# A gated delta layer restaged: silu before the next tap, P and A by blocks of four chunks, substitution on 16 rows

## What was changed

- First block: silu of tile f-1 runs ahead of the tap of tile f on ScalarE, and the gates' projections stand ahead of the turning of a tile, by the list `GATES`.
- P and A: the mask and the subtraction leave VectorE. GpSimd masks the broadcast sums, and ScalarE takes the subtraction as the bias of its exponential, one chunk at a time. TensorE makes P and A by blocks of four chunks of one head, and the turned features are kept by ScalarE and VectorE by turns.
- Substitution: both groups run on VectorE, on the two 16-row halves of each 32x32 block at once, with 32x32 transposes by VectorE in place of the transfers through DRAM. Two further products per batch on TensorE (`x16`, `y16`) complete the 32-row blocks.
- Merges: products read the turned blocks where they lie, `W` is made for four heads side by side, and the last batch goes in two halves.
- `keep_busy` adds products of TensorE whose results nobody reads. The output weights are loaded in the block of the walk, and the norm at the end uses the tile `TT`. The masked value is -1e30.

Core of the diff:

```diff
+    def keep_busy(pe, bank_of, n):
+        for _ in range(n):
+            pe.matmul(psum[:, bank_of, :], ident[:], XNT[:, 0, 0:HALF], start=True, stop=True)
...
+            flat = {name: [sbm(f"{name}_{n}", [P, BLOCK + T32]) for n in range(NG)] for name in ("minus_a_blocks", "t_blocks")}
+            MA, TB = ([a[:, 0:BLOCK].rearrange("p (i t) -> p i t", t=T32) for a in flat[name]]
+                      for name in ("minus_a_blocks", "t_blocks"))
+            outer = sbm("outer_products", [P, 2 * (T16 // 2) ** 2])
+            high_half = sbm("rows_from_16", [P, 1])
+            AD = [sbm("diagonal_blocks", [P, T32, T32]),
+                  core.arena[:, EA_ARENA:EA_ARENA + T32 * T32].rearrange("p (c n) -> p c n", n=T32)]
...
+            def compact_diagonals(act, pair):
+                n, s = slot_of(2 * NT * pair)
+                for q in range(4):
+                    act.activation(AD[n][group(q), s:s + 2 * NT, :], EA[group(q), 2 * NT * pair:2 * NT * (pair + 1), group(q)],
+                                   ACT.Copy).then_inc(compact[n], 1)
+            def lay_a_blocks(dve, n):
+                dve.transpose(MA[n].rearrange("p j t -> p t j"), AD[n][:].rearrange("p c t -> p t c")).then_inc(laid[n], 1)
+            def turn_t_blocks(dve, n):
+                dve.transpose(AD[n][:].rearrange("p c j -> p j c"), TB[n].rearrange("p t j -> p j t")
+                              ).then_inc(t_turned[n], 1)
+                dve.transpose(MA[n].rearrange("p c t -> p t c"), TB[n]).then_inc(t_turned[n], 1)
+            def turn_rows(dve, n):
+                dve.transpose(MA[n].rearrange("p c t -> p (c t)"), AD[n][:].rearrange("p c j -> p (c j)")
+                              ).then_inc(t_turned[n], 1)
+            def diagonal(a):
+                return a[:].rearrange("p (d r) -> p d r", d=2)[:, :, 0:T16 * T32].rearrange("p d (t j) -> p d t j", j=T32)
+            def substitute(dve, n, steps):
+                step = swept[n]
+                a, t = diagonal(flat["minus_a_blocks"][n]), diagonal(flat["t_blocks"][n])
+                if 0 in steps:
+                    dve.wait_ge(t_eye, 16 * NG)
+                    dve.wait_ge(laid[n], 1)
+                for i in steps:
+                    rows, cols = T16 - 1 - i, i + 1
+                    prod = outer[:, 0:2 * rows * cols].rearrange("p (d t j) -> p d t j", d=2, j=cols)
                     if i:
-                        eng.wait_ge(step, 2 * i)
-                    eng.tensor_tensor(prod, MA[n][:, i, i + 1:].unsqueeze(2).broadcast_to([blocks, rows, cols]),
-                                      TB[n][:, i, 0:cols].unsqueeze(1).broadcast_to([blocks, rows, cols]),
+                        dve.wait_ge(step, 2 * i)
+                    dve.tensor_tensor(prod, a[:, :, i, i + 1:T16].unsqueeze(3).broadcast_to([P, 2, rows, cols]),
+                                      t[:, :, i, 0:cols].unsqueeze(2).broadcast_to([P, 2, rows, cols]),
                                       ALU.mult).then_inc(step, 1)
-                    eng.wait_ge(step, 2 * i + 1)
-                    eng.tensor_tensor(TB[n][:, i + 1:, 0:cols], TB[n][:, i + 1:, 0:cols], prod,
+                    dve.wait_ge(step, 2 * i + 1)
+                    dve.tensor_tensor(t[:, :, i + 1:, 0:cols], t[:, :, i + 1:, 0:cols], prod,
                                       ALU.add).then_inc(step, 1)
-                eng.wait_ge(step, 2 * (T32 - 1))
-                eng.tensor_copy(MA[n][:], TB[n][:].rearrange("p t j -> p j t")).then_inc(step, 1)
-            def load_a_blocks(sp, n):
-                for q in range(4):
-                    sp.dma_start(a_scratch[n][q].rearrange("c j t -> j c t"), EA[group(q), chunks_of(n), group(q)]
-                                 ).then_inc(a_written[n], 16)
-                sp.wait_ge(a_written[n], 64)
-                sp.dma_start(MA[n][:].rearrange("p j t -> p (j t)"), a_scratch[n].rearrange("q c j t -> (q c) (j t)")
-                             ).then_inc(a_loaded[n], 16)
-            def store_t_blocks(sp, n):
-                sp.wait_ge(swept[n], 2 * T32 - 1)
-                for i, o in enumerate((MA, TB)):
-                    sp.dma_start(t_scratch[n][i].rearrange("q c j t -> (q c) (j t)"),
-                                 o[n][:].rearrange("p j t -> p (j t)")).then_inc(t_written[n], 16)
+                if T16 - 2 in steps:
+                    dve.wait_ge(step, 2 * (T16 - 1))
...
                             for f in range(NF + 1):
+                                if f >= 1:
+                                    act.wait_ge(conv, (TAPS - 1) * f)
+                                    act.activation(Y[:, f - 1, :], Y[:, f - 1, :], ACT.Silu).then_inc(silu, 1)
                                 if f < NF:
                                     act.wait_ge(proj, f + 1)
                                     act.activation(Y[:, f, :], psum[:, 2 * (f % 2):2 * (f % 2) + 2, :
                                                                     ].rearrange("p a n -> p (a n)"),
                                                    ACT.Copy, scale=cw[:, f, TAPS - 1:TAPS]).then_inc(tapped, 1)
+                                for t in GATES[f]:
+                                    gate(t)
                                 if f >= 1:
-                                    act.wait_ge(conv, (TAPS - 1) * f)
-                                    act.activation(Y[:, f - 1, :], Y[:, f - 1, :], ACT.Silu).then_inc(silu, 1)
                                     for half in range(NH2):
                                         n = 2 * (f - 1) + half
                                         act.wait_ge(turned, n + 1)
                                         act.activation(YT[:, 4 * half:4 * half + 4, (f - 1) * P:f * P],
                                                        psum[:, 4 + n % 2, :].rearrange("p (t n) -> p t n", t=4),
                                                        ACT.Copy).then_inc(kept, 1)
-                                gate(f)
-                            for t in range(NF + 1, NT):
-                                gate(t)
...
+                                sp.dma_start(flat["t_blocks"][n][:, 0:BLOCK],
+                                             d["eye"].rearrange("(a n) -> a n", a=1).broadcast_to([P, T32 * T32])
...
+                            pe.wait_ge(ch, 16)
+                            keep_busy(pe, 7, 6)
...
+                            act.activation(table[:], core.eps[:], ACT.Exp)
...
-                        pool.tensor_scalar(mask[:], tri[:], -MASKED, MASKED, ALU.mult, ALU.add).then_inc(masked, 1)
+                        pool.memset(AD[1][:, GCH[1]:, :], 0.0)
+                        for n, b in enumerate(blocks):
+                            pool.wait_ge(g_spread[b[0]], 16)
+                            own = EA[:, of(b)]
+                            pool.affine_select(out=own, in_=own, compare_op=ALU.is_ge, fill=MASKED, base=0,
+                                               pattern=[[0, 4], [1, P]], channel_multiplier=-1).then_inc(e_masked, 1)
...
-                            f, half = pairs[n][0][0] // 4, pairs[n][0][1]
-                            pe.wait_ge(kept, EACH * (2 * f + half + 1))
-                            if n >= 1:
-                                pe.wait_ge(a_done, 2 * n - 1)
+                            h, half = blocks[n]
+                            f, rows = h // 4, slice(32 * (h % 4), 32 * (h % 4) + 32)
+                            for odd in range(2):
+                                pe.wait_ge(kept[odd], (EACH * (2 * f + half + 1) + 1 - odd) // 2)
+                            if n >= 3:
+                                pe.wait_ge(a_done, n - 2)
+                            if n in (0, 2, 4):
+                                keep_busy(pe, 2 + 2 * (n % 3), 1)
                             for j in range(4):
                                 cols = slice((4 * half + j) * P, (4 * half + j + 1) * P)
-                                for i, (h, _) in enumerate(pairs[n]):
-                                    rows = slice(32 * (h % 4), 32 * (h % 4) + 32)
-                                    last = pe.matmul(slot(2 * n + i)[:, j // 2, j % 2], KNT[rows, f, cols],
-                                                     QKT[rows, :, f, cols], start=True, stop=True)
-                                    if j == 3:
-                                        last.then_inc(pa_in, 1)
+                                last = pe.matmul(slot(n)[:, j // 2, j % 2], KNT[rows, f, cols], QKT[rows, :, f, cols],
+                                                 start=True, stop=True)
+                                if j == 3:
+                                    last.then_inc(pa_in, 1)
+                                if j % 2 and j // 2 < len(TURNS_IN[n]):
+                                    turn(TURNS_IN[n][j // 2])
                         for n in range(EACH):
+                            if n == 2:
+                                keep_busy(pe, 2, 1)
```

(291 more changed lines are left out.)

159 lines of the change are left out of this document (59 added, 100 removed).

## What the kernel has to compute

```python
def short_conv(x, w):
    K = w.shape[1]
    xp = jnp.pad(x, ((0, 0), (K - 1, 0), (0, 0)))
    y = sum((xp[:, i:i + x.shape[1], :] * w[:, i] for i in range(K)))
    return jax.nn.silu(y)
...
def _step(S, xs):
    qt, kt, vt, gt, bt = xs
    S = S * jnp.exp(gt)[..., None, None]
    pred = jnp.einsum('bhk,bhkv->bhv', kt, S)
    delta = (vt - pred) * bt[..., None]
    S = S + jnp.einsum('bhk,bhv->bhkv', kt, delta)
    return (S, jnp.einsum('bhk,bhkv->bhv', qt, S))
...
q = short_conv(hidden_states @ Wq, conv_wq).reshape(b, t, NUM_HEADS, HEAD_K)
k = short_conv(hidden_states @ Wk, conv_wk).reshape(b, t, NUM_HEADS, HEAD_K)
v = short_conv(hidden_states @ Wv, conv_wv).reshape(b, t, NUM_HEADS, HEAD_V)
beta = jax.nn.sigmoid(hidden_states @ Wb)
g = -jnp.exp(A_log) * jax.nn.softplus(hidden_states @ Wa + dt_bias)
o = gated_delta_rule(q, k, v, g, beta)
gate = (hidden_states @ Wg).reshape(b, t, NUM_HEADS, HEAD_V)
o = o * jax.lax.rsqrt(jnp.mean(o * o, -1, keepdims=True) + EPS) * norm_weight
o = o * jax.nn.silu(gate)
return o.reshape(b, t, VALUE_DIM) @ Wo
...
x = x + _L0_attn_a_ref(_layernorm(x, axis=-1), ...)
x = x + _L0_ffn_ref(_layernorm(x, axis=-1), ...)
x = x + _L0_attn_b_ref(_layernorm(x, axis=-1), ...)
x = x + _L0_ffn_ref(_layernorm(x, axis=-1), ...)
x = x + _L1_attn_a_ref(_layernorm(x, axis=-1), ...)
x = x + _L1_ffn_ref(_layernorm(x, axis=-1), ...)
x = x + _L1_attn_b_ref(_layernorm(x, axis=-1), ...)
x = x + _L1_ffn_ref(_layernorm(x, axis=-1), ...)
```

## The kernel as it stood

| | us |
|---|---|
| median of 3 runs | 1550.88 |
| lowest, highest | 1550.71, 1554.65 |
| the profiled execution's own time | 1545.75 |
| its span in the profile | 1544.0 |

### Its profile

The page is one execution under the profiler, slowest core; times in us unless marked ns, Lnnn a source line. Parts: engine busy times, 40 slices in busy tenths (PEclk is TensorE's granted clock), DMA queues, the critical chain, the costliest instruction groups (busy, mean ns, idle before and its releaser), DMA issues. The chain is left out here.

```text
span 1544.0 us, 31244 instructions
## 1 busy us (share of the span) xinstructions
PE 1339.6 (87%) x12873; PEld 752.5 (49%) x12881; DVE 919.0 (60%) x2164; ACT 681.9 (44%) x987; POOL 305.8 (20%) x394
## 2 busy tenths in 40 slices
PE   7999997987150998899999989999789999989999
PEld 3355544553130877363555545436235555555436
DVE  3899965744886246665999935433445555535431
ACT  5578786634250223644777762111334444442110
POOL 4340440001308000006100000110333434210110
PEclk9999998998665599998999998999679999998999
DMA  3222200000312100003222030000300000000000
GB/s 89 59 42 62 61 2 32 1 12 0 103 41 51 28 5 1 14 1 64 38 37 40 13 100 0 1 9 0 62 10 16 14 16 14 9 1 1 0 0 28
DMA packets 51808, 41.64 MB, mean 27 GB/s; under 512 B 26498, under 2 KB 41971, under 8 KB 51667
## 3 DMA queue, kind: packets, MB, share of 16 engines
q1 hardware_dynamic: 51666, 39.65, 11.9%
HBM read 20.33 MB, written 3.43 MB: 15 GB/s over the span
## 5 line engine op out<-in xcount | busy, mean ns | idle before, releaser
L586 DVE TENSOR_REDUCE row_max_pieces<-psum 128x1 f32<-128x512 f32 (+3 forms) x672 | 407.2, 647 | 125.0 <-PE psum L481 122.6
L685 ACT ACTIVATE probs<-psum 128x1024 f32<-128x1024 f32 (+7 forms) x384 | 343.8, 900 | 219.8 <-PE psum L481 219.4
L535 PE MATMUL psum<-probs,v_ones 128*32 128x256 f32 (+1 forms) x2688 | 239.3, 377 | 8.6 <-POOL probs L470 4.2
L481 PE MATMUL psum<-q_all,k_head 97*32 97x512 f32 (+3 forms) x1536 | 193.8, 497 | 3.5 <-issue 3.5
L481 PE MATMUL psum<-k_stack,q_stack 96*32 96x512 bf16 x2048 | 162.6, 387 | 5.5 <-DVE row_max_pieces L586 3.3
L481 PE MATMUL psum<-q_stack,k_stack 97*32 97x512 bf16 x2048 | 160.8, 385 | 0.0
L535 PEld LDWEIGHTS psum<-probs,v_ones 128*32 128x32 f32 x2688 | 88.6, 109 | 85.1 <-POOL probs L470 21.2
L481 PE MATMUL psum<-k_head_bf,q_all_bf 80*32 80x512 bf16 (+3 forms) x768 | 96.6, 349 | 5.2 <-POOL q_all_bf L2314 3.7
L481 PEld LDWEIGHTS psum<-q_all,k_head 97*32 97x32 f32 x1536 | 79.2, 110 | 34.9 <-issue 9.3
L481 PEld LDWEIGHTS psum<-k_stack,q_stack 96*32 96x32 bf16 x2048 | 58.2, 97 | 71.9 <-DVE row_max_pieces L586 20.4
L481 PEld LDWEIGHTS psum<-q_stack,k_stack 97*32 97x32 bf16 x2048 | 59.5, 97 | 50.7 <-issue 3.8
(11 more groups left out here) (324 smaller groups left out, 2096.0 us busy)
## 6 DMA issues: line engine op xcount, KB each, us to landing
q_stack<-arena SPq DMA_DIRECT2D x32, 96.0 KB, 2.7
k_stack<-arena SPq DMA_DIRECT2D x32, 96.0 KB, 2.7
arena<-gd_g_sums SPq DMA_DIRECT2D x6, 512.0 KB, 5.9
q_stack<-arena SPq DMA_DIRECT2D x32, 64.0 KB, 2.3
k_stack<-arena SPq DMA_DIRECT2D x32, 64.0 KB, 2.3
x_tokens<-in_x SPq DMA_DIRECT2D x4, 256.0 KB, 4.2
k_stack<-arena SPq DMA_DIRECT2D x32, 32.0 KB, 2.3
q_stack<-arena SPq DMA_DIRECT2D x32, 32.0 KB, 2.0
```

Of the source, the lines that this page charges most:

```text
L481: last = pe.matmul(o[j:j + 32], by[:, j:j + 32], rows, **flags)
L535: last = pe.matmul(psum[32 * g:32 * g + VW, PVB, a - g * D:D], V[:, c, h, :], pr[:, n % PB, a:(g + 1) * D], start=(c == 0), stop=(c == (2 ...
L586: last = dve.reduce_max(mx[:, h % 2, qt, i:i + 1], o[:, 0:plain], AX.X)
L685: act.activation(pr[:, n % PB, q_from(c):], psum[:, 2 * (n % 2):2 * (n % 2) + 2, :].rearrange("p a n -> p (a n)")[:, q_from(c):], ACT.Exp, ...
```

## Forecast, written ahead of the run

The prediction took the gated delta layer to be bound by chains of short waits, not one engine; savings of 11 (first block), 13 (P and A) and 27 us (inversion) summed to 51 off 1550.9, giving 1500 us, between 1479 and 1519.

## Timing with the edit

New time over old: 0.9616, so faster.

The changed kernel took 1490.78 us (median of 4 runs, 1489.74 to 1491.46) against 1550.8 us: a ratio of 0.9616, 95% interval 0.9595 to 0.9637. The profiled executions lie 54.9 us apart (spans 1544.0 and 1489.1); that of before was one of its fastest.

The account below looks back on a forecast made before the run.

Parts of the forecast that it names:

- The sum: Whole kernel: 11 + 13 + 27 = 51 us off 1550.9, giving 1500 us, between 1479 and 1519.
- First block: First block: tap-to-tap cycle falls from 9.7 us to 6.5 to 7, set by TensorE's own work; saves about 11 us.
- P and A: Block of P and A: load moves from busy VectorE to GpSimd and ScalarE; 29 to 31 us instead of 44, minus 13.
- Inversion: End of P and A to the walk: fewer steps, transposes replacing DRAM transfers, faster merges; 72 us instead of 99, minus 27.
- the padding speeds the merges: Merges in the inversion: about 51 us at clock 0.56; padding should raise the clock; no separate saving given.
- The strongest way to the other side: GpSimd's masks and scalings stretch VectorE's products while small products and padding run at lower clock: 1556 us; slower has chance 0.02.

## Afterwards

### Why the prediction was right

**The sum.** Forecast: 51 us off, 1500 us (1479 to 1519). Measured: 1490.8 us, which is 60 us between the medians and 54.9 us between the profiled executions. The terms were 11 us for the first block, 13 for P and A and 27 for the inversion, and measured 14.0, 12.2 and 29.1. The main cause of the gain is that these three blocks of one layer got shorter. The largest share is the inversion, which went from 98.0 to 68.9 us, half of that by the halved sweeps. Nothing outside the layer moved: from the walk to the end the kernel took 989.9 us before and 990.6 after.

**First block: right, undersized, by another bound.** I took a tile for 6.5 to 7 us, "set by TensorE's own work". It came every 6.04 us, and what set it is the ring of tap (1.10), three convolution steps (3.92) and silu (1.06) on ScalarE and VectorE; TensorE's work for a tile, 5.64 us between projections, fits inside. With the first block alone changed, the kernel took 1535.2 us against 1550.2.

**P and A: the size was right, the reason incomplete.** The step was that VectorE was bound by its load and that moving the subtraction off it frees it. Part of that load was no work. In the timeline of the kernel before, one of VectorE's subtractions beside a scaling of GpSimd, twice, and then one with GpSimd idle:

```profile
413.88 2.82 POOL L1393 TENSOR_TENSOR k_beta_eg<-conv_tokens,key_factors 128x1536 f32<-128x1536 f32 x1
414.00 2.86 DVE L1461 SCALAR_TENSOR_TENSOR arena<-arena,g_sums,zero_or_masked 128x128 f32<-128x128 f32 x1
...
419.52 5.38 POOL L1396 TENSOR_TENSOR conv_tokens<-conv_tokens,beta 128x3072 f32<-128x3072 f32 x1
419.63 5.42 DVE L1461 SCALAR_TENSOR_TENSOR arena<-arena,g_sums,zero_or_masked 128x128 f32<-128x128 f32 x1
...
425.23 0.34 DVE L1461 SCALAR_TENSOR_TENSOR arena<-arena,g_sums,zero_or_masked 128x128 f32<-128x128 f32 x1
```

Four scalings of GpSimd ran in this block, and four of the first eight subtractions each ended some 0.15 us after one of them; the other four took 0.34 us. The eight took 14.9 us together instead of some 2.3 at the later pace of four in 1.13 us, so about 12.6 of the 26.2 us of subtractions were waiting (an estimate from these rows). With two of the four scalings left out, which makes the result another, and the old form of the block, P and A took 35.7 us instead of 45.2 and the kernel 1537.7 instead of 1548.8. The Trainium skill, "SBUF — State Buffer", section "SBUF: two separate sides", tells of a pair of ports that VectorE, when it reads two inputs from SBUF, and a GpSimd instruction that reads SBUF hold in turn, each for a whole instruction. The trace agrees: 2.86 us beside a scaling of 2.82, 5.42 beside one of 5.38.

What I left out of this term is the clock. With the unread products taken out of it and out of the block ahead, the rearranged block took 47.9 us at 0.50 in one execution, with TensorE busy for 45.2 of them, and 42.7 us at 0.58 in another. With them it took 33.0 at 0.98, and in the kernel before 45.2 at 0.73. VectorE then waited 14.9 to 16.7 us for TensorE's products, against 5.4 with the padding. Moving the load made TensorE the engine that is waited for, and the gain hangs on its clock. That the term came out at 12.2 us for 13 is therefore in part luck: I had counted on the padding for the merges, not here.

**Inversion: right, two of its parts weighed wrong.** The step was that half as many steps and no trip through DRAM shorten the wait for the 32-row blocks, and that the padding speeds the merges. The halved sweep took 8.6 us for a group (431.7 to 440.3). With the sweep back on 32 rows, still on VectorE and still without DRAM, the inversion took 83.4 us: 14.5 of the 29.1 us are the halves, net of the two products that complete them. The other 14.6 us are the rest together: the DRAM trip (13.1 us from the end of VectorE's sweep to the first product in the kernel before, a copy of 1.3 us included, and 2.3 in the changed one), the collision with GpSimd, W in 5.5 instead of 12.8 us of products. These overlap and I did not split them. The collision I had not seen: beside GpSimd, VectorE's sweep of the kernel before took 33.3 us, and 23.3 us with GpSimd's sweep held until it had ended. And I counted on the padding to speed the merges. It did raise the clock there (0.58 to 0.81), but the inversion took 67.6 us without any padding and 68.9 us with it.

**The strongest way to the other side did not come.** It was that GpSimd's masks and scalings would stretch VectorE's products while TensorE stayed at the lower clock, and that this would end at 1556 us. Beside the scalings of 404 to 418 us the products took 0.67 to 0.69 us, as anywhere else in the block, and the clock was 0.98 there and 0.81 in the inversion. In the timeline of the changed kernel, VectorE and GpSimd at the same moment:

```profile
406.86 0.69 DVE L1507 TENSOR_TENSOR p_by_key<-psum,arena 128x512 f32<-128x512 f32 x1 [0.43 <-PE psum L1448]
...
406.83 2.77 POOL L1416 TENSOR_TENSOR k_beta_eg<-conv_tokens,key_factors 128x1536 f32<-128x1536 f32 x1
```

These products read one input from PSUM and one from SBUF, while the stretched subtractions read both from SBUF. By the same section of "SBUF — State Buffer" in the Trainium skill, only two inputs from SBUF (or a fast two-port mode) meet GpSimd, and that fits the difference seen here.

**What stays open.** Without any padding, three of four executions of the changed kernel took 1535 to 1542 us and one 1504.7; the one that was profiled, at 1536.3 us, walked at 0.50, at 9.63 us a chunk instead of 5.26. With three unread products just ahead of the walk, four of four stayed at 1504 to 1514. Four against four, on two different chips (the kernel before took 1548.8 us on the one and 1550.2 on the other), is a hint that these products hold the walk's clock, no proof, and why the kernel before walked at 0.98 without padding was not tried. Why the new P and A without padding had 0.50 in one execution and 0.58 in the other, with the same instructions, stays open too.

### What to carry to other kernels

Before moving work off a busy VectorE, look for the same instruction at two durations: where it is several times longer while GpSimd runs, and as long as GpSimd's own instruction, the load is a collision; here only instructions with two inputs in SBUF showed it. After moving it, ask which engine is waited for next and at which clock it runs: here the rearranged block was worth 12.2 us at 0.98, 2.5 us at 0.58 and less than nothing at 0.50. Padding with unread products gained 10 to 15 us in that block, where VectorE waited for TensorE, and nothing in the inversion; test it stage by stage.

### What the hardware showed that I had not expected

- Even tiny instructions are held: a VectorE product of 31 elements took 0.70 us beside a GpSimd instruction of 0.68 us and 0.19 us alone. GpSimd lost less by it: its sweep took 38.3 us beside VectorE's and 36.0 us after it.
- Without padding TensorE stayed at 0.50 for 47.9 us of P and A although it was busy for 45.2 of them, and, in the execution of 1536.3 us, for a window of 25 us of the walk without a gap. The Trainium skill, "TensorE: Matmul & The Clock Gate", section "What's actually happening", says that activity releases the lower clock; in these two stages the trace shows a busy engine that stayed at it. The same instructions of P and A had 0.58 in another execution, and the walk 0.98 to 0.99 with three unread products ahead of it or all of them.
- A transpose of 32x32 blocks by VectorE over 128x1024 elements took 1.9 us when one side was strided and 1.25 us when both ran in order, in the changed kernel.
